# Kept slots on DVE, the candidate's bias on ACT, and another order of DVE and PE in the last half-iteration

### What is the reference?

```python
Pn = rmsnorm(P, input_norm_w); k_proj = Pn @ Wk.T; v_proj = Pn @ Wv.T
for _ in range(3):
    q_proj = rmsnorm(slots, slot_norm_w) @ Wq.T
    attn = softmax(einsum('bkd,bmd->bkm', q_proj, k_proj) * SCALE, axis=-2)
    attn = attn / (sum(attn, axis=-1, keepdims=True) + EPS)
    updates = einsum('bkm,bmd->bkd', attn, v_proj)
    # GRU cell: gx = updates @ wih.T + bih, gh = slots @ whh.T + bhh
    r = sigmoid(xr + hr); z = sigmoid(xz + hz); n = tanh(xn + r * hn)
    slots = (1 - z) * n + z * slots
x = x + slots
# Switch FFN on layernorm(x): top-1 of softmax(x @ Wg), position in the expert by a cumsum,
# tokens beyond the capacity dropped, gelu(expert_in @ W1[e]) @ W2[e], gathered and scaled by the gate
x = x + ffn(layernorm(x))
```

### What was edited?

- `z_scale` and `z_times` on POOL go. DVE gets `kept_slots`, one operation (z + 1) h, ahead of `weigh_n` in every half. So that no factor is needed, h is kept doubled: the first slots are copied with a scale of 2, whhT and Msc are halved, the square takes a scale of 0.5, `new_slots` becomes 0.5 d - n (z - 1), and `final_x` adds 0.5 h.
- The bias matmul in `slots_n`, its tiles, loads and preparation go. ACT gets `bias_n`, an Identity activation with a bias that reads and writes the same PSUM tile. It signals `hb`; `reset_hn` waits for it, and `attn_r` on PE waits for it for both batches of the group. In ACT's list the first one stands behind `exps`, the second behind the two squares.
- In the last half DVE's order is: weigh_n(0), x2_stats(0), choose(0), x2_stats(1), x2_shift(0), place(0), dispatch_hot(0), x2_shift(1), x_low(0), dispatch_hot(1), scale_logits(0), x_low(1), weigh_n(1), then as before. PE's slot_rows(0) and (1) move from before dispatch(0) to behind up(0).

```diff
--- before.py
+++ after.py
...
@@ -253,10 +249,6 @@
             sp.dma_start(wih_t[:, :, :], wih.rearrange("(a p) d -> p a d", p=P)).then_inc(wih_in, 16)
             load_x(2)
             load_x(3)
-            sp.wait_ge(bn_set, 1)
-            for k in range(2):
-                sp.dma_start(bn_rows[k * M:k * M + 1, :],
-                             bhh[2 * D:G3].rearrange("(a d) -> a d", d=D)).then_inc(bn_in, 16)
             sp.wait_ge(wih_in, 16)
             sp.dma_start(W1_t[:, :, :], W1.rearrange("e d h -> d e h")).then_inc(w1_in, 16)
             sp.dma_start(W2_t[:, :, :, :], W2.rearrange("e (j p) d -> p e j d", p=P)).then_inc(w2_in, 16)
@@ -318,16 +310,6 @@
                 pool.wait_ge(s["mse"], t + 1)
                 nc.gpsimd.tensor_tensor(rho[g][:, :], mse[g][:, :], mhalf[:, 0:NB], ALU.pow).then_inc(s["rho"], 1)
 
-            def z_scale(g, i, t):
-                s, b, k = S[g], batch(g, i), BG * t + i + 1
-                pool.wait_ge(s["tz"], k)
-                nc.gpsimd.tensor_scalar(d_b[:, b, :], z_b[:, b, :], 0.5, 0.5, ALU.mult, ALU.add).then_inc(s["z"], 1)
-
-            def z_times(g, i, t):
-                s, b, k = S[g], batch(g, i), BG * t + i + 1
-                pool.wait_ge(s["z"], k)
-                nc.gpsimd.tensor_tensor(d_b[:, b, :], d_b[:, b, :], h[:, b, :], ALU.mult).then_inc(s["zh"], 1)
-
             def x2_rstd(b):
 
                 cs = slice(b * C, (b + 1) * C)
@@ -340,19 +322,9 @@
             x_rstd(2)
             x_rstd(3)
             for half in range(HALVES - 1):
-                t, g = divmod(half, NG)
                 ot, og = divmod(half + 1, NG)
                 rho_step(og, ot)
-                z_scale(g, 0, t)
-                z_scale(g, 1, t)
-                z_times(g, 0, t)
-                z_times(g, 1, t)
-
-            t, g = ITERS - 1, NG - 1
-            z_scale(g, 0, t)
-            z_times(g, 0, t)
-            z_scale(g, 1, t)
-            z_times(g, 1, t)
+
             for b in range(B):
                 x2_rstd(b)
 
@@ -386,12 +358,12 @@
             def square(g, i, t):
                 s, b = S[g], batch(g, i)
                 act.wait_ge(s["h_ready"], BG * t + i + 1)
-                nc.scalar.activation(h2[:, b, :], h[:, b, :], ACT.Square).then_inc(s["sq"], 1)
+                nc.scalar.activation(h2[:, b, :], h[:, b, :], ACT.Square, scale=0.5).then_inc(s["sq"], 1)
 
             def first_slots(b):
 
                 act.wait_ge(xnT, b + 1)
-                nc.scalar.activation(h[:, b, :], x_bank[b][:, :], ACT.Copy).then_inc(S[b // BG]["h_ready"], 1)
+                nc.scalar.activation(h[:, b, :], x_bank[b][:, :], ACT.Copy, scale=2.0).then_inc(S[b // BG]["h_ready"], 1)
 
             def vw_out(k):
                 b = VW_ORDER[k]
@@ -403,9 +375,9 @@
             first_slots(1)
             square(0, 1, 0)
             act.wait_ge(wtr, 4)
-            nc.scalar.activation(whhT[:, 0:2 * D], bank[1][:, 0:2 * D], ACT.Copy)
-
-            nc.scalar.activation(whhT[:, 2 * D:G3], bank[1][:, 2 * D:G3], ACT.Copy, scale=0.5).then_inc(wtr_c, 1)
+            nc.scalar.activation(whhT[:, 0:2 * D], bank[1][:, 0:2 * D], ACT.Copy, scale=0.5)
+
+            nc.scalar.activation(whhT[:, 2 * D:G3], bank[1][:, 2 * D:G3], ACT.Copy, scale=0.25).then_inc(wtr_c, 1)
             nc.scalar.activation(cols[:, 0:6], bank[1][:, G3:G3 + 6], ACT.Copy).then_inc(wtr_c, 1)
             def wih_out():
 
@@ -423,6 +395,12 @@
                 act.wait_ge(s["rh"], k)
                 nc.scalar.activation(halves(r_b[:, b, :]), RV[i], ACT.Tanh, bias=half_b[:, 0:1],
                                      scale=0.5).then_inc(s["tr"], 1)
+
+            def bias_n(g, i, t):
+
+                s, k = S[g], BG * t + i + 1
+                act.wait_ge(s["hn"], k)
+                nc.scalar.activation(HV[i], HV[i], ACT.Identity, bias=half_b[:, 2:3]).then_inc(s["hb"], 1)
 
             def update(g, i, t):
                 s, b, k = S[g], batch(g, i), BG * t + i + 1
@@ -489,7 +467,9 @@
             square(1, 0, 0)
             first_slots(3)
             square(1, 1, 0)
-            act.wait_ge(hb_set, 2)
+            act.wait_ge(hb_set, 3)
+            bias_n(0, 0, 0)
+            bias_n(0, 1, 0)
 
             for half in range(HALVES - 1):
                 t, g = divmod(half, NG)
@@ -501,9 +481,11 @@
                 candidate(g, 0, t)
                 candidate(g, 1, t)
                 exps(og, ot)
+                bias_n(og, 0, ot)
                 if t + 1 < ITERS:
                     square(g, 0, t + 1)
                     square(g, 1, t + 1)
+                bias_n(og, 1, ot)
 
             t, g = ITERS - 1, NG - 1
             reset(g, 0, t)
@@ -525,7 +507,7 @@
 
             def gelu(s):
                 if s == 1:
-                    act.wait_ge(S[1]["zh"], BG * ITERS)
+                    act.wait_ge(x2T, B)
                 if s >= 2:
                     act.wait_ge(yP, s - 1)
                 for e in range(2):
...
@@ -631,7 +611,7 @@
                           bank[0][:, B * M:2 * B * M].rearrange("p (b m) -> p b m", m=M).unsqueeze(2)
                           .broadcast_to([P, B, P // M, M])).then_inc(kv_c, 1)
             dve.wait_ge(m_p, 1)
-            v.tensor_scalar(Msc[:, :], bank[3][:, 0:B * M], cols[:, 6:7], SCALE, ALU.mult, ALU.mult).then_inc(m_c, 1)
+            v.tensor_scalar(Msc[:, :], bank[3][:, 0:B * M], cols[:, 6:7], 0.5 * SCALE, ALU.mult, ALU.mult).then_inc(m_c, 1)
             v.tensor_copy(Wg_c[:, :], bank[3][:, 256:256 + E]).then_inc(m_c, 1)
             def squares(g, t):
                 dve.wait_ge(S[g]["ms"], t + 1)
@@ -699,9 +679,16 @@
 
                 s, b, k = S[g], batch(g, i), BG * t + i + 1
                 dve.wait_ge(s["tr"], k)
-                dve.wait_ge(s["hn"], k)
+                dve.wait_ge(s["hb"], k)
                 v.scalar_tensor_tensor(out=HV[i], in0=halves(r_b[:, b, :]), scalar=1.0, in1=HV[i],
                                        op0=ALU.add, op1=ALU.mult).then_inc(s["q"], 1)
+
+            def kept_slots(g, i, t):
+
+                s, b, k = S[g], batch(g, i), BG * t + i + 1
+                dve.wait_ge(s["tz"], k)
+                v.scalar_tensor_tensor(out=d_b[:, b, :], in0=z_b[:, b, :], scalar=1.0, in1=h[:, b, :],
+                                       op0=ALU.add, op1=ALU.mult).then_inc(s["zh"], 1)
 
             def weigh_n(g, i, t):
 
@@ -715,31 +702,24 @@
                 s, b, k = S[g], batch(g, i), BG * t + i + 1
                 dve.wait_ge(s["c"], k)
                 dve.wait_ge(s["zh"], k)
-                v.scalar_tensor_tensor(out=h[:, b, :], in0=n_b[:, b, :], scalar=-0.5, in1=d_b[:, b, :],
-                                       op0=ALU.mult, op1=ALU.add).then_inc(s["h_ready"], 1)
+                v.scalar_tensor_tensor(out=h[:, b, :], in0=d_b[:, b, :], scalar=0.5, in1=n_b[:, b, :],
+                                       op0=ALU.mult, op1=ALU.subtract).then_inc(s["h_ready"], 1)
 
             def final_x(b):
 
                 g, i = b // BG, b % BG
                 dve.wait_ge(xTc, b + 1)
                 dve.wait_ge(S[g]["h_ready"], BG * ITERS + i + 1)
-                v.tensor_tensor(xT[:, b, :], xT[:, b, :], h[:, b, :], ALU.add).then_inc(x2T, 1)
+                v.scalar_tensor_tensor(out=xT[:, b, :], in0=h[:, b, :], scalar=0.5, in1=xT[:, b, :],
+                                       op0=ALU.mult, op1=ALU.add).then_inc(x2T, 1)
 
             def half_biases():
 
                 dve.wait_ge(wtr_c, 3)
-                v.tensor_tensor(half_b[:, :], cols[:, 0:2], cols[:, 3:5], ALU.add).then_inc(hb_set, 1)
+                v.tensor_tensor(half_b[:, 0:2], cols[:, 0:2], cols[:, 3:5], ALU.add).then_inc(hb_set, 1)
                 dve.wait_ge(hb_set, 1)
-                v.tensor_scalar(half_b[:, :], half_b[:, :], 0.5, None, ALU.mult).then_inc(hb_set, 1)
-
-            def half_bn():
-
-                dve.wait_ge(bn_in, 32)
-                v.tensor_scalar(bn_half[:, :], bn_rows[:, :], 0.5, None, ALU.mult).then_inc(bn_set, 1)
-                dve.wait_ge(bn_set, 3)
-                v.scalar_tensor_tensor(out=bn_half[M:2 * M, :], in0=bn_rows[M:2 * M, :], scalar=0.5,
-                                       in1=bn_half[M:2 * M, :].bitcast(f32), op0=ALU.mult,
-                                       op1=ALU.subtract).then_inc(bn_set, 1)
+                v.tensor_scalar(half_b[:, 0:2], half_b[:, 0:2], 0.5, None, ALU.mult).then_inc(hb_set, 1)
+                v.tensor_scalar(half_b[:, 2:3], cols[:, 5:6], 0.5, None, ALU.mult).then_inc(hb_set, 1)
 
             def x2_stats(b):
                 dve.wait_ge(x2c, b + 1)
@@ -826,7 +806,6 @@
 
 
             half_biases()
-            half_bn()
             squares(0, 0)
             x_stats(2)
             x_stats(3)
@@ -849,6 +828,8 @@
                 spread_rho(og, ot)
                 scaled_scores(og, ot)
                 maxima(og, ot)
+                kept_slots(g, 0, t)
+                kept_slots(g, 1, t)
                 weigh_n(g, 0, t)
```

(17 more changed lines are left out.)

12 lines of the change are left out of this document (3 added, 9 removed).

### Where does the old version spend its time?

The page is one execution under the profiler, slowest core; times in us unless marked ns, Lnnn a source line. Parts: engine busy times, 40 slices in busy tenths (PEclk is TensorE's granted clock), DMA queues, the critical chain, the costliest instruction groups (busy, mean ns, idle before and its releaser), DMA issues.

```text
span 156.6 us, 2834 instructions
## 1 busy us (share of the span) xinstructions
PE 133.4 (85%) x1063; PEld 100.4 (64%) x1063; DVE 104.1 (66%) x306; ACT 75.2 (48%) x148; POOL 49.1 (31%) x69
## 2 busy tenths in 40 slices
PE   0798899899899899898978608989999999999970
PEld 0594567475575574664735507769998798999740
DVE  2965961698796996997996869908688312163361
ACT  2545670733815824734506564547594136343531
POOL 4732804280862844824901950002300000000000
PEclk9999999999999999999999965599999999999998
DMA  4989980000000000000000000000000000031004
GB/s 134 269 234 345 308 224 1 0 0 0 6 0 0 2 4 0 0 0 2 4 0 0 0 0 0 0 4 0 0 4 2 0 4 0 0 100 38 0 0 134
DMA packets 7857, 7.13 MB, mean 46 GB/s; under 512 B 410, under 2 KB 5796, under 8 KB 7844
## 3 DMA queue, kind: packets, MB, share of 16 engines
q1 hardware_dynamic: 7408, 6.76, 14.7%
q10 hardware_dynamic: 436, 0.20, 0.5%
HBM read 5.91 MB, written 1.05 MB: 44 GB/s over the span
## 4 chain that ended last, share of the span: by engine, by line
PE 54%; DVE 17%; POOL 15%; ACT 6%; issue 3%; DMA 2%; ACTq 0%; DVEq 0%
PE ps L1279 10%; PE ps L1267 10%; POOL d_b L329 9%; PE ps L1185 6%; PE ps L1293 5%; PE ps L1109 5%; PE ps L1101 5%; POOL d_b L324 4%; DVE h L718 4%; ACT z_b L430 3%; DMA x_tok<-in_x_dram 2%; PE ps L977 2%; PE ps L1169 2%; DVE attn L695 2%; DVE rhoT L689 1%
## 5 line engine op out<-in xcount | busy, mean ns | idle before, releaser
L711 DVE SCALAR_TENSOR_TENSOR n_b<-z_b,n_b 128x512 f32<-128x512 f32 x12 | 18.3, 1555 | 1.8 <-ACT n_b L436 1.6
L329 POOL TENSOR_TENSOR d_b<-d_b,h 128x512 f32<-128x512 f32 x12 | 17.3, 1456 | 0.2
L424 ACT ACTIVATE r_b<-ps,half_b 128x512 f32<-128x512 f32 x12 | 7.6, 684 | 19.6 <-PE ps L1109 19.6
L1267 PE MATMUL ps<-h,W_t 128*128 128x128 f32 x128 | 15.9, 277 | 0.9 <-ACT h L466 0.8
L1267 PEld LDWEIGHTS ps<-h,W_t 128*128 128x128 f32 x128 | 15.1, 192 | 2.1 <-issue 1.4
L1109 PE MATMUL ps<-attn,VW 32*128 32x256 f32 x144 | 12.9, 426 | 3.8 <-DVE ps L703 2.5
L900 DVE TENSOR_TENSOR y_lo<-ps,y_hi 128x256 fp32r<-128x256 f32 x8 | 3.4, 425 | 18.1 <-ACT y_hi L541 18.1
L1101 PE MATMUL ps<-h,whhT 128*128 128x256 f32 x48 | 13.5, 403 | 1.1 <-ACT z_b L430 1.1
L389 ACT ACTIVATE h<-h 128x512 f32<-128x512 f32 x12 | 7.4, 630 | 13.0 <-DVE h L718 12.9
L703 DVE SCALAR_TENSOR_TENSOR ps<-r_b,ps 128x512 f32<-128x512 f32 x12 | 7.8, 693 | 8.4 <-ACT r_b L424 8.4
L1109 PEld LDWEIGHTS ps<-attn,VW 32*128 32x128 f32 x144 | 5.6, 182 | 10.9 <-DVE ps L703 4.9
(11 more groups left out here) (166 smaller groups left out, 281.8 us busy)
## 6 DMA issues: line engine op xcount, KB each, us to landing
W_t<-in_L_ffn_W_dram SPq DMA_DIRECT2D x1, 2048.0 KB, 10.1
x_tok<-in_x_dram SPq DMA_DIRECT2D x4, 256.0 KB, 3.8
out_dram<-h SPq DMA_DIRECT2D x4, 256.0 KB, 2.3
n_b<-in_L_xattn_gru_whh_dram SPq DMA_DIRECT2D x1, 192.0 KB, 4.1
n_b<-in_L_xattn_gru_wih_dram SPq DMA_DIRECT2D x1, 192.0 KB, 3.2
n_b<-in_ctx_dram ACTq DMA_DIRECT2D x1, 64.0 KB, 2.9
Wq_t<-in_L_xattn_Wq_dram SPq DMA_DIRECT2D x1, 64.0 KB, 3.7
n_b<-in_L_xattn_Wk_dram ACTq DMA_DIRECT2D x1, 64.0 KB, 3.4
```

Of the source, the lines that this page charges most:

```text
L329: nc.gpsimd.tensor_tensor(d_b[:, b, :], d_b[:, b, :], h[:, b, :], ALU.mult).then_inc(s["zh"], 1)
L711: v.scalar_tensor_tensor(out=n_b[:, b, :], in0=z_b[:, b, :], scalar=-1.0, in1=n_b[:, b, :], op0=ALU.add, op1=ALU.mult).then_inc(s["c"], 1)
L1267: last = mm(hid_bank[e][:, j * BG * CAP:(j + 1) * BG * CAP], W1_t[:, ex_, j * P:(j + 1) * P], rhs, start=True, stop=True)
```

### How long did it take before?

| | us |
|---|---|
| median of 3 runs | 157.21 (157.12 to 157.91) |
| the profiled execution | 158.32 |
| its span in the trace | 156.6 |

### What did the forecast say?

It took POOL's z_scale and z_times, slowing DVE's weigh_n beside them, to hold the loop's period. Loop 3.70, start-up 0.70 and last half 0.95 sum to 5.35 us: 157.21 to 151.9 us, range 149.8 to 154.0.

### What happened to the run time?

The kernel now needs 3.4% less time.

The changed kernel takes 152.0 us (median of 4 runs, 151.72 to 152.54) against 157.21: a ratio of 0.966, 95% interval 0.962 to 0.971. The forecast was 151.9. The profiled execution took 152.54 us, 0.5 us above its median, with a span of 150.7 against 156.6. The profiled execution of before lay 1.1 us above its median, so the spans differ by 5.9 us where the medians differ by 5.2.

What follows compares the result with a forecast made beforehand.

Steps and rivals of the forecast that it cites:

- The period: Loop, attn_r to attn_r: 11.02 us falls to 10.2 to 10.3 without POOL's z work, 3.7 us over five periods.
- What is last in it: End of each period: ACT's second bias releases attn_r, gaining 0.72 us; DVE's path to attn gains 0.82; PE not last.
- Start-up: Before the first attn_r: bn_half and two bias matmuls go, a small operation and a wait come; 0.70 us gained.
- dispatch(0): Last half, PE: waits only for x_high(0), starting at 93.55, 2.7 us earlier, 11.3 us after the last attn_r.
- slot_rows behind up(0): Last half, PE: moved to where PE never rests, they cost their full 0.84 us.
- The dispatch stretch: Sixteen dispatch matmuls at 0.48 us, full clock back 6.6 us after PE takes up work; up(0) 1.8 us earlier.
- part 3: Last half: new order on DVE and PE brings up(0) 1.8 us earlier, less slot_rows' 0.84; net 0.95 us gained.
- B: Rival: PE's clock stays up or returns much sooner in the last half; 150.0 us, chance 0.12.
- C: Rival: ACT's bias is dearer, 0.85 to 0.95 us, adding 2.2 us over the loop; 154 us, chance 0.14.
- E: Rival: the in-place bias, from 1.3 us on, holds the path; 160.9 us at 1.58, chance 0.03 with F.
- D: Rival: the clock stays low 3 to 4 us into the experts' stage, +1.8 us; 153.7 us, chance 0.10.
- F: Rival: kept_slots run as slow as weigh_n had, five periods 9 us dearer; chance 0.03 with E.

Runs made afterwards that it cites:

- e1: Kernel before with only the kept slots on DVE (h doubled); bias matmul and old last half stay: 155.49 us, ratio 0.984.
- e8: Changed kernel with one more full-tile ACT pass, a square into an unread tile, ahead of the second bias in every half: ratio 0.975.
- e2: Kernel before with the bias on ACT as its only edit; POOL keeps z_scale and z_times: ratio 0.995.
- e9: The changed kernel, unchanged, run again on another occasion: ratio 0.962 to the kernel before.
- e3: Changed kernel with the old order of the last half on DVE and PE put back: 152.31 us, ratio 0.963.
- e4: Kernel before with only the new order of the last half; POOL's z work stays: 157.0 us, ratio 0.994.
- e10: Changed kernel with the old order of the last half, same kernel as e3, run again on one chip with e9: ratio 0.962.
- e7: Changed kernel with slot_rows back ahead of dispatch(0) and 11 and 14 narrow unused matmuls around positions(0): ratio 0.953.
- e11: Changed kernel with slot_rows back ahead of dispatch(0) and added unused fp32 matmuls of 256 columns, one between the dispatches: 149.65 us, ratio 0.948.
- e6: Changed kernel with 11 added unused 128x128 matmuls ahead of positions(0) and 24 behind it: ratio 0.959.
- e12: e11 with x2_shift(1) moved earlier on DVE, between batch 0's second and third dispatch columns: 149.6 us, ratio 0.946.

### Why was the prediction right, and where it was not?

The total was met to 0.1 us in the median and to 0.6 us in the span (151.3 forecast, 150.7 measured). That the median was met so closely is luck: the span's sum was 0.55 us short, and the medians happen to differ by 0.7 us less than the spans of the two profiled executions. By its own steps:

- **The period.** 10.30 forecast, 10.29 to 10.30 measured; five of them gave 51.47 instead of 55.10, 3.63 us against 3.7. The mechanism that made it was also right: weigh_n at 0.69 us throughout, einv no longer held behind it, the path over denominators and attn as the next to matter. One word of it is loose: weigh_n (z_b, n_b) and POOL's z_times (d_b, h) don't work on the same tiles. The exact number is partly luck, as the next point shows.
- **What is last in it.** Wrong in the name. The step had ACT's second bias release attn_r, 0.1 us behind attn, and PE's own path out of the race. ACT's bias took 0.66 us, not 0.68, and bias and squares followed each other at about 0.55, so it ended 10.04 us after attn_r instead of 10.24, 0.26 before the next one. attn came 0.1 us later than computed: slots_n took 0.97 us in the chain, the forecast had 0.87. It gained 0.73 us, not 0.82, and stands where ACT had been forecast; one error took the place of the other. PE's own list ends within 0.05 us of attn: e1 shows that matmuls added there are paid in full (0.42 for 0.44 us), e8 that an ACT pass is not (0.39 for 0.6). The fifth period was not 0.1 us shorter than the others, because attn, not ACT, releases it: PE is idle for 0.96 us ahead of it.
- **Start-up.** 0.70 forecast, 0.8 measured against before (27.16 to 26.34), 0.9 in e2. Counted from PE's first transpose it is 0.8 and 1.1.
- **dispatch(0)** was forecast at 93.55 - 82.26 = 11.3 after attn_r and started at 11.25. **slot_rows behind up(0)** were forecast at 0.84 us and cost 0.85 (tail 54.25 against 53.40).
- **The dispatch stretch** holds the mis-sized terms: up(0) gained 2.3 us instead of 1.8, the 0.5 us by which the span beat the forecast. I had a dispatch matmul at 0.48 us at the low clock; the eight from 89.06 to 92.61 took 0.44 each, since the 1.91 us of four includes the modelled tail (0.2 us by this). And "if it again comes 6.6 us after PE takes up work" didn't hold: the full clock came 5.8 us after in after (0.3 us by this), 5.0 in e9, which is the same kernel, and in e3, and 3.2 in e4. The two parts of the 0.5 us are estimates from these rows.
- **What part 3 is due to.** The sum was near and its cause wrong, so that part 3 came close by luck. It forecast 0.95 us, and in the spans the stretch from the last attn_r to the end gained 1.45 us. It put the gain down to the order of the last half. e3 and e10 show that the old order has the same time, as soon as POOL is free: the last z_times had stood ahead of rstd on POOL's queue and held it for nearly 0.8 us of the 0.95 that dispatch gained. The forecast looked at what POOL's work did to DVE there and not at what it did to its own queue. What is left of the new order, 0.6 us at up(0), was taken back by slot_rows. The whole gain is there without the new order: on one chip e9 and e10 are both at 0.962, and e3 is at 0.963. On e3's chip, where e3 is 5.8 us below before by its ratio, the kept slots alone are 2.5 us (e1) and the bias alone 0.8 (e2); the other 2.5 us come only with both.
- **The rivals.** B did not occur by itself; its price was right, 1.8 us between two executions of e7 (forecast 1.9), and it takes added work in PE's waits (e7, e11). C and E fell with bias_n at 0.66 us. D did not occur in any profiled execution: the clock was back before up(0) each time. F fell with kept_slots at 0.69 us.
- **The rules weighed.** The Trainium skill, "SBUF — State Buffer", section "SBUF: two separate sides", would have had `first` wait for POOL's pow; after shows the pow from 84.72 to 85.73 and `first` at 84.76 for 0.24 us: the trace disagrees again, for a pow on a 128x4 tile. Beside POOL's full-tile z_times it does fit the sign: in e4 `first` took 0.44 us there. The Trainium skill, "ScalarE: Activation LUTs", section "Step-by-step: what each stage is for", has ScalarE's writes to PSUM come with less latency than those to SBUF. The trace agrees in sign: 0.662 us for the bias into PSUM against 0.684 for the tanh into SBUF. As the function differs too, and the squares, from SBUF to SBUF, took 0.62, it doesn't separate the two.

### What carries over to other kernels?

A slow helper engine costs in three places, and only one is visible as a wait: its own time on the path, the time of the engine that reads the same memory beside it, and whatever stands behind it in its own queue; look at all three before moving an order around. When two engines are both near the bound, as DVE and PE here, an edit on one can be worth nothing until the other is made too, so measure them together and apart. Work moved into a stage where an engine never rests costs its full time there; the same work inside a wait is nearly free, and may even keep that engine's clock up.

### What did the runs show of the hardware?

- The clock's return is not a constant after PE takes up work: 6.6, 5.8, 5.0 and 3.2 us in before, after, e3 and e4. Nor is it a constant of the kernel: 5.8 and 5.0 in after and e9, 5.0 and 4.1 in e3 and e10. Executions of one kernel differ in their spans by 1.3 us for after (149.5 to 150.8) and by 2.0 us for before on the chip of e1 to e4 (155.2 to 157.2).
- A PE shown busy 3.56 us of 3.80 with matmuls of 128 columns, each behind its own weight load, lost its clock in one execution (e6) and kept it in another (e7). With fp32 matmuls of 256 columns in the same waits none of ten executions lost it, by their mean clocks (e11, e12); losing it costs 1.8 us of span.
- A DVE operation with two SBUF inputs beside POOL's full-tile work took 1.58 us in the median, 0.69 us alone, and `first`, 128x64, took its usual 0.23 us beside a pow on a 128x4 tile and 0.44 beside a full-tile z_times (e4).
- The fastest kernel of the study is after with slot_rows back, the wide matmuls in PE's waits and the earlier shift (e12): 149.6 us, 5.4% below before and 1.6% below the changed kernel by their ratios on one chip (0.9463 against 0.9621).
